# Cross-network tower on one core: the ahead-of-time store and pair load of each chunk moved from SP's DMA queue to ACT's

## The chip, the cores and the metric

One core of a Trainium2 chip runs the whole kernel. The metric is device time in microseconds of one execution. TensorE is called PE here, VectorE DVE, ScalarE ACT, GpSimd POOL, SyncE SP. A "q" behind a name (SPq, ACTq) is that engine's sequencer, which waits on semaphores and issues DMAs.

## The reference, cut to what matters

A batch of 512 samples looks up 39 fields of 16 components each (x). Three layers of a compressed interaction network follow, then a small dense tower. Each layer multiplies x with a hidden map h field by field and contracts the products with weights:

```
e = stack([tbl_f[ids[:, f]] for f in range(39)], axis=1)        # (512, 39, 16)
h = x = e
for i, (W, b) in enumerate(zip(Ws, bs)):                        # three layers, 128 channels
    z = einsum('bfd,bgd->bfgd', x, h)
    cur = relu(einsum('bfgd,fgl->bld', z, W.reshape(F0, Fk, 128)) + b)
    h, direct = cur[:, :64], cur[:, 64:]      # last layer: all 128 are direct
# concat of the direct parts, summed over the 16 components, then dense layers 272-512-256-1
```

## The kernel before

**Chunks and steps.** The batch is cut into 16 chunks of 32 samples, so a chunk has 512 columns (32 samples by 16 components). A step c does layer 1 of chunk c, then layer 0 of chunk c+1, then layer 2 of chunk c; layer 0 of chunk 0 is done ahead of step 0. Layers 1 and 2 have 20 tiles of 128 rows (two fields by 64 hidden channels), layer 0 has 7 tiles of 117 rows (three distances by 39 fields).

**Units.** Tiles go in pairs, called units, of three kinds, in an order written by hand in KINDS: layer 1 is NSDSNSDSNN, layer 0 is SDSN, layer 2 is NNSDNSHDSNN (H is a half tile). DVE makes the product of every unit (`product`, line 602). An N unit goes to PE as it is (`whole`). An S or D unit is split first: ACT copies the high part (`z_hi`, line 502), then POOL (S, line 321) or DVE (D, line 611) subtracts it for the low part (`z_lo`), and PE does three passes. ACT also drains the accumulators: `hidden` is the relu that the next layer's products read, `direct` the one that is summed. `x_to_psum` (line 488) copies a chunk's x into PSUM for layer 0.

**How x gets into place.** POOL gathers the rows of a chunk with ten indirect DMAs into `looked_up` (two buffers, line 310), the first five counted by `gathered_early`, the rest by `gathered_late`. Five DMAs store them to `x_scratch` in DRAM, transposed to 60 rows of 512 columns: three that need the early gathers (two of 128x5 pieces of 64 bytes, line 359, and one of 32 pieces, line 367), two that need the late ones. All five count on `x_stored`. From the scratch, three loads fill `pair_x` for layer 0 (117 rows each): x itself, 2 KB a row (line 386, `x_f_loaded`), part 0 of two tiles, 4 KB a row, and part 1 of five tiles, 10 KB a row (line 375, `pair_x_loaded`): 351 rows and 1.92 MB in all. `pair_x` has one buffer. Fifteen loads fill `field_x` for layers 1 and 2 (line 395), in five parts of three loads (64, 32 and 32 rows of 8 KB): 640 rows and 5.24 MB. `field_x` has two buffers.

**SP's order.** SP issues all of that on its own queue. For each step s it goes through this list, for chunk s.c+2, in which each wait stands ahead of all that follows:

```
store_x(s.c + 2)
sp.wait_ge(x_stored[s.u], (s.turn + 2) * STORE_INC)
sp.wait_ge(*layer0_made(s.c + 1))      # pair_x is free: layer 0 of step s has been multiplied
for part in range(2):
    load_pair_x(s.c + 2, part)
# five parts of field_x; each waits for the layer-2 unit of step s that read that part last
```

The pair_x of chunk c+2 is read by DVE in layer 0 of step c+1 and the field_x of chunk c+2 in layer 1 of step c+2. Part 0 of pair_x is read by the first unit of layer 0 (S), part 1 by the second (D, `zp<-pair_x`). ACT issues DMAs at the start only, for ids, biases and weights.

Of the kernel before, what the change touches and what calls it, by code (L numbers as in the profile page):

```python
# [5 lines left out]
BATCH, FIELDS, DIM = 512, 39, 16  # L6
# [5 lines left out]
CHUNK_B = 32  # L12
COLS = CHUNK_B * DIM
CHUNKS = BATCH // CHUNK_B

LANES = P // CHUNK_B
GATHERS = -(-FIELDS // LANES)
# [74 lines left out]
AHEAD_GATHERS = 7  # L92
GATHERS_AFTER = (1, 1, 1, 1, 1, 2, 1, 1, 1)
X_TO_PSUM = 8


class Ring:
# [56 lines left out]
def build(nc, ids, bases, table, w0a, w0b, w1, w2, cin_b, dense, wt1, wt2, wt3, bt1, bt2, out):  # L154
    ctx = ExitStack()
    with ctx:
# [135 lines left out]
        def layer0_made(c):  # L292

            if c == 0:
                return first_z_ready, len(LAYER[0])
            return made(STEPS[c - 1], LAYER[0][-1])

        block = ctx.enter_context(nc.Block())


# [47 lines left out]

        @block.sync
        def _(sp):  # L350
            def store_x(c):

                u, turn = c % 2, c // 2

                def store(first_row, j0, j1, lanes):
                    n = lanes * CHUNK_B
                    dst = bass.AP(x_dram.tensor, (c * ROWS_X + first_row) * COLS,
                                  [[DIM, n], [LANES * COLS, j1 - j0], [1, DIM]])
                    sp.dma_start(dst, looked_up[0:n, u, j0:j1, :]).then_inc(x_stored[u], 16)  # L359

                sp.wait_ge(gathered_early[u], (turn + 1) * 16 * WRAP_GATHERS)
                store(1, 0, WRAP_GATHERS, LANES)
                store(1 + FIELDS, 0, WRAP_GATHERS, LANES)
                j, lane = divmod(HALF, LANES)
                assert j < WRAP_GATHERS
                dst = bass.AP(x_dram.tensor, c * ROWS_X * COLS, [[DIM, CHUNK_B], [1, DIM]])
                sp.dma_start(dst, looked_up[lane * CHUNK_B:(lane + 1) * CHUNK_B, u, j, :]).then_inc(x_stored[u], 16)  # L367
                sp.wait_ge(gathered_late[u], (turn + 1) * 16 * (GATHERS - WRAP_GATHERS))
                store(1 + WRAP, WRAP_GATHERS, GATHERS - 1, LANES)
                store(1 + (GATHERS - 1) * LANES, GATHERS - 1, GATHERS, LAST_LANES)  # L370

            def load_tiles(c, t0, t1, loaded):
                src = bass.AP(x_dram.tensor, (c * ROWS_X + 1 + t0) * COLS,
                              [[COLS, FIELDS], [TILES0 * COLS, PER_TILE], [1, (t1 - t0) * COLS]])
                sp.dma_start(pair_x[:, t0:t1].rearrange("p t c -> p (t c)"), src).then_inc(loaded, 16)  # L375

            def load_pair_x(c, part):

                t0, t1 = ((0, UNIT), (UNIT, TILES0))[part]
                if c == 0 and part == 1:  # L380
                    load_tiles(c, t0, t0 + UNIT, pair_x_loaded[part])
                    load_tiles(c, t0 + UNIT, t1, first_rest_loaded)
                    return
                if part == 0:
                    src = bass.AP(x_dram.tensor, (c * ROWS_X + 1) * COLS, [[COLS, FIELDS], [0, PER_TILE], [1, COLS]])
                    sp.dma_start(pair_x[:, TILES0], src).then_inc(x_f_loaded, 16)
                load_tiles(c, t0, t1, pair_x_loaded[part])

            def load_field_x(c, u, part):

                t0, n = part * PART * UNIT, PART * UNIT
                for first, end, row in BLOCKS:
                    src = bass.AP(x_dram.tensor, (c * ROWS_X + row + t0) * COLS, [[0, end - first], [1, n * COLS]])
                    dst = field_x[first:end, u, t0:t0 + n]
                    sp.dma_start(dst.rearrange("p t c -> p (t c)"), src).then_inc(field_x_loaded[u][part], 16)  # L395

            def load_top():

                for dst, src in ((wt1_sb, wt1[0:2 * P].rearrange("(k p) n -> p k n", p=P)),
                                 (wt1d_sb, wt1[2 * P:2 * P + DENSE]), (dense_sb, dense),  # L400
                                 (wt2_sb, wt2.rearrange("(k p) n -> p k n", p=P)),
                                 (wt3_sb[:], wt3), (bt1_sb[:], bt1), (bt2_sb[:], bt2)):
                    sp.dma_start(dst, src).then_inc(top_loaded, 16)

            store_x(0)
            sp.wait_ge(x_stored[0], STORE_INC)
            for part in range(2):
                load_pair_x(0, part)

            sp.wait_ge(first_rest_loaded, PAIR_X_INC)  # L410
            for part in range(FIELD_PARTS):
                load_field_x(0, 0, part)
                if part == FIRST_PARTS - 1:
                    store_x(1)


            sp.wait_ge(x_stored[1], STORE_INC)
            sp.wait_ge(x_in_psum, 1)
            sp.wait_ge(*layer0_made(0))
            for part in range(2):  # L420
                load_pair_x(1, part)

            sp.wait_ge(w_hi_ready, 3)
            sp.wait_ge(w_lo_ready, 3)
            sp.wait_ge(first_z_used, 1)
            for part in range(FIELD_PARTS):
                load_field_x(1, 1, part)

            for s in STEPS[:-2]:
                store_x(s.c + 2)  # L430
                sp.wait_ge(x_stored[s.u], (s.turn + 2) * STORE_INC)

                sp.wait_ge(*layer0_made(s.c + 1))
# [21 lines left out]
        def _(act):  # L455
# [71 lines left out]
            def finish_layer2(s):  # L527
# [3 lines left out]
                    act.wait_ge(summed2, s.c)  # L531
                relu(direct2[:], acc_of(2, s)[:], cin_b_sb[:, 2:3]).then_inc(drained[2], 1)

            x_to_psum(0)
# [302 lines left out]
```

## Time and profile before

| | |
|---|---|
| median of 3 runs | 656.14 us (654.67 to 662.38) |
| the profiled execution | 654.77 us, of which 653.0 us are the span that the trace shows |
| PE, DVE, POOL, ACT busy | 93%, 83%, 76%, 50% of the span |
| granted PE clock | 0.992 of full speed on average |
| SP's DMA queue (q1) | 117.67 MB in 53748 packets, busy 74.6% of 16 engines |
| ACT's DMA queue (q10) | 3.63 MB, 1.6% |
| POOL's DMA queue (q0) | 1.29 MB, 1.8% |

The span is the time from the first to the last instruction; the other 1.8 us of the execution lie around it. A busy share is an average over start, steps and end, so a step has to be looked at by itself. DMA-issuing instructions are shown on SPq or ACTq with their duration, and do not count as busy.

### The profile page before, as it was taken

Reading aid. Unit: us, or ns where it says so; the run is one execution under the profiler, and the core shown is the slowest. Engines: PE = TensorE matmul, PEld = TensorE weight load, DVE = VectorE, ACT = ScalarE, POOL = GpSimd, SP = SyncE. Lnnn points to the kernel's source line nnn. Section 1 sums busy time; section 2 is a strip of 40 time slices with the busy share of each in tenths; the row PEclk is TensorE's granted clock in tenths of the full one; section 3 lists DMA queues with packets and bytes.
Section 4 is the critical chain, followed back from the end, with each engine's and each line's share of the span. In section 5 each row is a group of like instructions: output and inputs, shape, how many; then the busy total and the mean of one; then the engine's idle time right before and its main releaser. Section 6 shows DMA issues by size and latency. Waiting matters only on the chain.

```text
span 653.0 us, 6277 instructions
## 1 busy us (share of the span) xinstructions
PE 604.8 (93%) x1990; PEld 365.3 (56%) x1990; DVE 543.8 (83%) x526; ACT 328.5 (50%) x382; POOL 493.4 (76%) x307
## 2 busy tenths in 40 slices
PE   0277899999999999999999999999999999999998
PEld 0034556565566656665665665565656665666553
DVE  2236897979899898989899898989898989999550
ACT  4132554554564655556546555455555556555313
POOL 5765688887888889897989887898979884656230
PEclk9988899999999999999999999999999999999999
DMA  6589959698897979796979969697979979695000
GB/s 229 129 231 247 232 153 235 155 237 200 209 241 186 261 182 232 186 245 153 219 155 229 201 159 228 171 245 180 233 164 232 211 183 241 176 220 141 0 1 0
DMA packets 59881, 122.97 MB, mean 188 GB/s; under 512 B 40024, under 2 KB 43096, under 8 KB 47597
## 3 DMA queue, kind: packets, MB, share of 16 engines
q1 hardware_dynamic: 53748, 117.67, 74.6%
q0 software_dynamic: 5120, 1.29, 1.8%
q10 hardware_dynamic: 980, 3.63, 1.6%
q8 instruction: 15, 0.25, 0.2%
q14 instruction: 18, 0.15, 0.1%
HBM read 120.58 MB, written 1.97 MB: 188 GB/s over the span
## 4 chain that ended last, share of the span: by engine, by line
PE 27%; SPq 26%; POOL 11%; DMA 10%; issue 10%; ACT 7%; DVE 7%; ACTq 0%; POOLq 0%; DVEq 0%
PE acc L684 24%; SPq L359 10%; SPq L367 7%; POOL z_lo L321 7%; SPq L395 6%; DMA pair_x<-x_scratch 5%; DMA x_scratch<-looked_up 5%; POOL looked_up L310 4%; ACT z_hi L502 4%; DVE whole L602 3%; ACT hidden L480 3%; DVE z L602 2%; SPq L375 1%; PE acc L712 1%; PE zp L766 1%
## 5 line engine op out<-in xcount | busy, mean ns | idle before, releaser
L321 POOL TENSOR_TENSOR z_lo<-z,z_hi 128x1024 fp32r<-128x1024 f32 x142 | 339.9, 2395 | 101.8 <-ACT z_hi L502 99.2
L684 PE MATMUL acc<-whole,w_whole 128*128 128x512 f32 (+1 forms) x542 | 252.1, 600 | 0.0
L502 ACT ACTIVATE z_hi<-z 128x1024 fp32r<-128x1024 f32 x142 | 150.4, 1059 | 188.1 <-DVE z L602 151.1
L602 DVE TENSOR_TENSOR whole<-field_x,hidden 128x1024 f32<-128x1024 f32 x144 | 162.8, 1147 | 32.5 <-ACT hidden L480 26.4
L310 POOL DMA_INDIRECT looked_up<-in_table,rows_all x160 | 152.8, 955 | 30.7 <-issue 25.7
L684 PE MATMUL acc<-z_hi,w_hi 128*128 128x512 f32 (+1 forms) x442 | 171.5, 469 | 2.1 <-ACT z_hi L502 2.1
L684 PEld LDWEIGHTS acc<-whole,w_whole 128*128 128x128 f32 (+1 forms) x542 | 102.1, 191 | 103.9 <-issue 96.8
L684 PE MATMUL acc<-z_lo,w_hi 128*128 128x512 f32 (+1 forms) x442 | 143.5, 406 | 11.8 <-DVE z_lo L611 5.9
L684 PE MATMUL acc<-z_hi,w_lo 128*128 128x512 f32 (+1 forms) x442 | 138.6, 395 | 0.0
L602 DVE TENSOR_TENSOR z<-field_x,hidden 128x1024 f32<-128x1024 f32 x112 | 135.0, 1205 | 0.0
L684 PEld LDWEIGHTS acc<-z_hi,w_hi 128*128 128x128 f32 (+1 forms) x442 | 84.2, 191 | 53.0 <-issue 33.9
L502 ACT ACTIVATE z_hi<-zp 128x1024 fp32r<-128x1024 f32 (+1 forms) x79 | 81.0, 1026 | 55.4 <-DVE zp L602 48.3
L684 PEld LDWEIGHTS acc<-z_lo,w_hi 128*128 128x128 f32 (+1 forms) x442 | 78.8, 189 | 47.6 <-POOL z_lo L321 21.7
L611 DVE TENSOR_TENSOR z_lo<-zp,z_hi 128x1024 fp32r<-128x1024 f32 (+1 forms) x79 | 95.6, 1210 | 0.0
L684 PEld LDWEIGHTS acc<-z_hi,w_lo 128*128 128x128 f32 (+1 forms) x442 | 83.7, 189 | 18.9
L602 DVE TENSOR_TENSOR zp<-field_x,hidden 128x1024 f32<-128x1024 f32 x64 | 77.8, 1215 | 1.8 <-DMA field_x<-x_scratch 1.8
L480 ACT ACTIVATE hidden<-acc,cin_b_sb 64x512 f32<-64x512 f32 x64 | 41.5, 649 | 39.5 <-PE acc L684 24.8
L602 DVE TENSOR_TENSOR zp<-pair_x,x_psum 117x1024 f32<-117x1024 f32 x15 | 18.4, 1225 | 27.8 <-DMA pair_x<-x_scratch 27.8
L480 ACT ACTIVATE direct<-acc,cin_b_sb 64x512 f32<-64x512 f32 (+1 forms) x48 | 32.9, 686 | 13.8 <-PE acc L712 13.0
L718 PE MATMUL acc<-field_x 117*128 117x512 f32 x14 | 9.4, 844 | 29.3 <-DVE field_x L668 29.3
L602 DVE TENSOR_TENSOR z<-pair_x,x_psum 117x1024 f32<-117x1024 f32 x30 | 36.2, 1207 | 0.0
L617 DVE TENSOR_REDUCE sums<-direct 128x32 f32<-128x512 f32 x32 | 20.4, 673 | 8.0 <-ACT direct L480 8.0
(46 smaller groups left out, 134.5 us busy)
## 6 DMA issues: line engine op xcount, KB each, us to landing
field_x<-x_scratch SPq DMA_DIRECT2D x80, 512.0 KB, 15.6
field_x<-x_scratch SPq DMA_DIRECT2D x160, 256.0 KB, 17.8
pair_x<-x_scratch SPq DMA_DIRECT2D x15, 1170.0 KB
pair_x<-x_scratch SPq DMA_DIRECT2D x17, 468.0 KB
pair_x<-x_scratch SPq DMA_DIRECT2D x16, 234.0 KB
field_x<-in_w ACTq DMA_DIRECT2D x2, 1280.0 KB, 9.6
looked_up<-in_table,rows_all POOLq DMA_INDIRECT x160, 7.8
x_scratch<-looked_up SPq DMA_DIRECT2D x32, 40.0 KB, 21.2
```

Of the source, the lines that this page charges most:

```text
L310: pool.indirect_dma_start(looked_up[0:n, u, j], None, table, bass.IndirectOffsetOnAxis(ap=rows_all[0:n, at:at + 1], axis=0),).then_inc((ga ...
L321: nc.gpsimd.tensor_tensor(z_lo[at, LO.slot(s.c, unit), 0:unit.n], z[at, Z.slot(s.c, unit), 0:unit.n], z_hi[at, HI.slot(s.c, unit), 0:unit. ...
L359: sp.dma_start(dst, looked_up[0:n, u, j0:j1, :]).then_inc(x_stored[u], 16)
L367: sp.dma_start(dst, looked_up[lane * CHUNK_B:(lane + 1) * CHUNK_B, u, j, :]).then_inc(x_stored[u], 16)
L395: sp.dma_start(dst.rearrange("p t c -> p (t c)"), src).then_inc(field_x_loaded[u][part], 16)
L480: return nc.scalar.activation(dst, src, ACT.Relu, bias=bias)
L502: nc.scalar.activation(z_hi[at, slot, 0:unit.n], src, ACT.Copy).then_inc(hi_ready, 1)
L602: nc.vector.tensor_tensor(dst, x, h, ALU.mult).then_inc(ready, 1)
L611: nc.vector.tensor_tensor(z_lo[at, LO.slot(s.c, unit), 0:unit.n], zp[at, ZP.slot(s.c, unit), 0:unit.n], z_hi[at, HI.slot(s.c, unit), 0:uni ...
L617: nc.vector.tensor_reduce(out=sums[:, k, cols], in_=src.rearrange("p (b d) -> p b d", d=DIM), axis=AX.X, op=ALU.add).then_inc(summed, 1)
L684: done = nc.tensor.matmul(dst, w[at, k], v[at, k], start=start and k == 0, stop=stop and k == unit.n - 1)
L718: done = nc.tensor.matmul(first_acc[:], staged[0][:, t], first_z[:, t], start=t == 0, stop=t == TILES0 - 1)
```

## The change

The five stores and three pair_x loads of chunks 2 to 15 are issued by ACT, on ACT's DMA queue, in between its own work of step c: the three early stores after unit 8 of layer 1 (an N unit; ahead of `x_to_psum`), the two late ones after unit 4 of layer 2 (N; behind the drain of layer 0), the three loads after unit 9 of layer 2 (N). Their waits move along: ACT waits for the gathers, for `x_stored` and for `layer0_made`. SP keeps chunks 0 and 1 whole, and all loads of field_x. Ahead of each chunk's field_x it still waits for `x_stored`. `store_x`, `load_tiles` and `load_pair_x` are the same functions as before, moved out of SP's block and with the queue as an argument. The core of the diff:

```diff
+EARLY_ROWS, LATE_ROWS, LOAD_PAIRS = 8, 4, 9
...
+        def store_x(q, c, early, late):
...
+            if early:
+                q.wait_ge(gathered_early[u], (turn + 1) * 16 * WRAP_GATHERS)
+                store(1, 0, WRAP_GATHERS, LANES)
+                store(1 + FIELDS, 0, WRAP_GATHERS, LANES)
...
+            if late:
+                q.wait_ge(gathered_late[u], (turn + 1) * 16 * (GATHERS - WRAP_GATHERS))
+                store(1 + WRAP, WRAP_GATHERS, GATHERS - 1, LANES)
+                store(1 + (GATHERS - 1) * LANES, GATHERS - 1, GATHERS, LAST_LANES)
...
             for s in STEPS[:-2]:
-                store_x(s.c + 2)
                 sp.wait_ge(x_stored[s.u], (s.turn + 2) * STORE_INC)
-
-                sp.wait_ge(*layer0_made(s.c + 1))
-                for part in range(2):
-                    load_pair_x(s.c + 2, part)
                 for part in range(FIELD_PARTS):
...
+            def load_chunk_ahead(s, unit):
+
+                if s.c + 2 >= CHUNKS:
+                    return
+                if unit is LAYER[1][EARLY_ROWS]:
+                    store_x(act, s.c + 2, True, False)
+                if unit is LAYER[2][LATE_ROWS]:
+                    store_x(act, s.c + 2, False, True)
+                if unit is LAYER[2][LOAD_PAIRS]:
+                    act.wait_ge(x_stored[s.u], (s.turn + 2) * STORE_INC)
+
+                    act.wait_ge(*layer0_made(s.c + 1))
+                    for part in range(2):
+                        load_pair_x(act, s.c + 2, part)
...
                 for i, unit in enumerate(s.units()):
                     high_part(s, unit)
+                    load_chunk_ahead(s, unit)
                     if i == X_TO_PSUM and s.more:
                         x_to_psum(s.c + 1)
```

On SP, one chunk before: the five stores, the three pair_x loads, then field_x (the first loads of it).

```order
L359 DMA x_scratch<-looked_up 128x5x16 [waits gathered_early1]
L359 DMA x_scratch<-looked_up 128x5x16
L367 DMA x_scratch<-looked_up 32x16
L359 DMA x_scratch<-looked_up 128x4x16 [waits gathered_late1]
L359 DMA x_scratch<-looked_up 96x16
L386 DMA pair_x<-x_scratch 117x1x512 [waits whole_ready,x_stored1]
L375 DMA pair_x<-x_scratch 117x1x1024
L375 DMA pair_x<-x_scratch 117x1x2560
L395 DMA field_x<-x_scratch 64x2048 [waits half_ready,whole_ready]
L395 DMA field_x<-x_scratch 32x2048 x2
L395 DMA field_x<-x_scratch 64x2048 [waits zp_ready]
L395 DMA field_x<-x_scratch 32x2048 x2
```

On SP, the same chunk after: field_x alone, ten rows for its fifteen loads.

```order
L398 DMA field_x<-x_scratch 64x2048 [waits half_ready,whole_ready,x_stored1]
L398 DMA field_x<-x_scratch 32x2048 x2
L398 DMA field_x<-x_scratch 64x2048 [waits zp_ready]
L398 DMA field_x<-x_scratch 32x2048 x2
L398 DMA field_x<-x_scratch 64x2048 [waits z_ready]
L398 DMA field_x<-x_scratch 32x2048 x2
L398 DMA field_x<-x_scratch 64x2048 [waits z_ready]
L398 DMA field_x<-x_scratch 32x2048 x2
L398 DMA field_x<-x_scratch 64x2048 [waits whole_ready]
L398 DMA field_x<-x_scratch 32x2048 x2
```

The eight instructions are gone from there, and the pair_x loads no longer stand ahead of the field_x loads in one queue. On ACT, layer 2 of a step before, from the drain of layer 0 on:

```order
L480 ACTIVATE hidden<-acc,cin_b_sb 64x512 [waits whole_used]
L480 ACTIVATE hidden<-acc,cin_b_sb 64x512
L480 ACTIVATE direct<-acc,cin_b_sb 64x512 [waits summed01]
L502 ACTIVATE z_hi<-z 128x1024 [waits z_ready,split_used]
L502 ACTIVATE z_hi<-zp 128x1024 [waits zp_ready,split_used]
L502 ACTIVATE z_hi<-z 128x1024 [waits z_ready,split_used] x2
L502 ACTIVATE z_hi<-zp 128x1024 [waits zp_ready,split_used]
```

On ACT, the same place after (the last row is already layer 1 of the next step):

```order
L478 ACTIVATE hidden<-acc,cin_b_sb 64x512 [waits whole_used]
L478 ACTIVATE hidden<-acc,cin_b_sb 64x512
L478 ACTIVATE direct<-acc,cin_b_sb 64x512 [waits summed01]
L307 DMA x_scratch<-looked_up 128x4x16 [waits gathered_late0]
L307 DMA x_scratch<-looked_up 96x16
L500 ACTIVATE z_hi<-z 128x1024 [waits z_ready,split_used]
L500 ACTIVATE z_hi<-zp 128x1024 [waits zp_ready,split_used]
L500 ACTIVATE z_hi<-z 128x1024 [waits z_ready,split_used]
L336 DMA pair_x<-x_scratch 117x1x512 [waits whole_ready,x_stored0]
L325 DMA pair_x<-x_scratch 117x1x1024
L325 DMA pair_x<-x_scratch 117x1x2560
L500 ACTIVATE z_hi<-z 128x1024 [waits z_ready,split_used]
```

Two stores have come in ahead of a z_hi, and three loads with their waits behind the last z_hi of layer 2. On ACT, the end of layer 1 after, where before no row stood between the first and the `x_psum` row:

```order
L500 ACTIVATE z_hi<-z 128x1024 [waits z_ready,split_used]
L307 DMA x_scratch<-looked_up 128x5x16 [waits gathered_early0]
L307 DMA x_scratch<-looked_up 128x5x16
L316 DMA x_scratch<-looked_up 32x16
L486 ACTIVATE x_psum<-pair_x 117x512 [waits whole_ready,x_f_loaded]
L500 ACTIVATE z_hi<-z 117x1024 [waits z_ready,split_used]
```

The three early stores now stand between the last z_hi of layer 1 and the copy of x to PSUM.

## Rows read from the trace of the kernel before

**Rows 1.** Windows: length, busy PE, PEld, DVE, ACT, POOL, PEclk, DMA share, GB/s.

```profile
254.75:290.51 35.76, 35.66 (x123) 22.27 (x123) 33.60 (x33) 19.92 (x23) 31.10 (x20) 1.00 0.88 216
...
65.00:77.00 12.00, 9.92 (x29) 6.08 (x28) 8.87 (x9) 5.30 (x7) 7.48 (x6) 0.86 1.02 233
95.00:100.00 5.00, 5.00 (x20) 3.47 (x19) 5.00 (x5) 3.38 (x4) 4.66 (x5) 1.00 0.96 277
105.00:117.00 12.00, 11.35 (x38) 6.83 (x37) 12.00 (x14) 8.38 (x11) 9.45 (x7) 1.00 1.02 234
```

**Rows 2.** Timeline of DVE, a step without DMA waits (idle before, releaser).

```profile
254.75 1.82 DVE L602 TENSOR_TENSOR whole<-field_x,hidden 128x512 f32<-128x512 f32 x2 [2.18 <-ACT hidden L480]
...
283.10 1.21 DVE L602 TENSOR_TENSOR zp<-pair_x,x_psum 117x1024 f32<-117x1024 f32 x1
...
290.51 1.82 DVE L602 TENSOR_TENSOR whole<-field_x,hidden 128x512 f32<-128x512 f32 x2 [2.16 <-ACT hidden L480]
```

**Rows 3.** Timeline of DVE, steps that wait for pair_x.

```profile
72.22 1.82 DVE L602 TENSOR_TENSOR whole<-field_x,hidden 128x512 f32<-128x512 f32 x2 [0.65 <-ACT hidden L480]
...
104.19 1.23 DVE L602 TENSOR_TENSOR zp<-pair_x,x_psum 117x1024 f32<-117x1024 f32 x1 [3.54 <-DMA pair_x<-x_scratch]
...
109.37 1.81 DVE L602 TENSOR_TENSOR whole<-field_x,hidden 128x512 f32<-128x512 f32 x2
...
544.91 1.81 DVE L602 TENSOR_TENSOR whole<-field_x,hidden 128x512 f32<-128x512 f32 x2
```

**Rows 4.** Waits of the whole span: us in total, times, longest.

```profile
DVE zp L602 <- DMA pair_x<-x_scratch: 27.8, 11, 4.4
```

**Rows 5.** Timeline of SP: DMA issues of one chunk, one of another.

```profile
147.82 10.45 SPq L367 DMA_DIRECT2D x_scratch<-looked_up  x1
158.31 0.99 SPq L359 DMA_DIRECT2D x_scratch<-looked_up  x2
164.02 0.88 SPq L386 DMA_DIRECT2D pair_x<-x_scratch  x1
...
166.69 9.03 SPq L395 DMA_DIRECT2D field_x<-x_scratch  x15
...
417.63 0.87 SPq L386 DMA_DIRECT2D pair_x<-x_scratch  x1
```

**Rows 6.** Chain that ended last, pieces in order of time (start, length).

```profile
158.78 5.23 DMA x_scratch<-looked_up
...
165.81 12.15 DMA pair_x<-x_scratch
...
419.42 11.21 DMA pair_x<-x_scratch
```

**Rows 7.** Timeline of ACT, the step of Rows 2.

```profile
262.02 1.06 ACT L502 ACTIVATE z_hi<-z 128x1024 fp32r<-128x1024 f32 x1
...
265.16 1.06 ACT L502 ACTIVATE z_hi<-z 128x1024 fp32r<-128x1024 f32 x1
270.82 1.06 ACT L502 ACTIVATE z_hi<-z 128x1024 fp32r<-128x1024 f32 x1 [4.59 <-DVE z L602]
...
280.66 0.60 ACT L488 ACTIVATE x_psum<-pair_x 117x512 f32<-117x512 f32 x1
```

**Rows 8.** Timelines of POOL and of PE, the same step.

```profile
266.65 2.44 POOL L321 TENSOR_TENSOR z_lo<-z,z_hi 128x1024 fp32r<-128x1024 f32 x1
...
269.14 0.74 PE L684 MATMUL acc<-z_lo,w_hi 128*128 128x512 f32 x2
```

**Rows 9.** DMA issues of the page: count, KB each, median us to landing.

```profile
looked_up<-in_table,rows_all POOLq DMA_INDIRECT x160, 7.8
x_scratch<-looked_up SPq DMA_DIRECT2D x32, 40.0 KB, 21.2
```

**Rows 10.** DMA queues from 11.4 to 12.4 us: packets, MB, share.

```profile
q10 hardware_dynamic: 41, 0.41, 96.3%
q0 software_dynamic: 39, 0.01, 4.1%
```

More of the change, by code:

```diff
@@ L296, in layer0_made, with store, load_tiles, load_pair_x @@
             return made(STEPS[c - 1], LAYER[0][-1])
+        def store_x(q, c, early, late):
+            u, turn = c % 2, c // 2
+            def store(first_row, j0, j1, lanes):
+                n = lanes * CHUNK_B
+                dst = bass.AP(x_dram.tensor, (c * ROWS_X + first_row) * COLS,
+                              [[DIM, n], [LANES * COLS, j1 - j0], [1, DIM]])
+                q.dma_start(dst, looked_up[0:n, u, j0:j1, :]).then_inc(x_stored[u], 16)
+            if early:
+                q.wait_ge(gathered_early[u], (turn + 1) * 16 * WRAP_GATHERS)
+                store(1, 0, WRAP_GATHERS, LANES)
+                store(1 + FIELDS, 0, WRAP_GATHERS, LANES)
+                j, lane = divmod(HALF, LANES)
+                assert j < WRAP_GATHERS
+                dst = bass.AP(x_dram.tensor, c * ROWS_X * COLS, [[DIM, CHUNK_B], [1, DIM]])
+                q.dma_start(dst, looked_up[lane * CHUNK_B:(lane + 1) * CHUNK_B, u, j, :]).then_inc(x_stored[u], 16)
+            if late:
+                q.wait_ge(gathered_late[u], (turn + 1) * 16 * (GATHERS - WRAP_GATHERS))
+                store(1 + WRAP, WRAP_GATHERS, GATHERS - 1, LANES)
+                store(1 + (GATHERS - 1) * LANES, GATHERS - 1, GATHERS, LAST_LANES)
+        def load_tiles(q, c, t0, t1, loaded):
+            src = bass.AP(x_dram.tensor, (c * ROWS_X + 1 + t0) * COLS,
+                          [[COLS, FIELDS], [TILES0 * COLS, PER_TILE], [1, (t1 - t0) * COLS]])
+            q.dma_start(pair_x[:, t0:t1].rearrange("p t c -> p (t c)"), src).then_inc(loaded, 16)
+        def load_pair_x(q, c, part):
+            t0, t1 = ((0, UNIT), (UNIT, TILES0))[part]
+            if c == 0 and part == 1:
+                load_tiles(q, c, t0, t0 + UNIT, pair_x_loaded[part])
+                load_tiles(q, c, t0 + UNIT, t1, first_rest_loaded)
+                return
+            if part == 0:
+                src = bass.AP(x_dram.tensor, (c * ROWS_X + 1) * COLS, [[COLS, FIELDS], [0, PER_TILE], [1, COLS]])
+                q.dma_start(pair_x[:, TILES0], src).then_inc(x_f_loaded, 16)
+            load_tiles(q, c, t0, t1, pair_x_loaded[part])
         block = ctx.enter_context(nc.Block())
@@ L350, in _ @@
         def _(sp):
[L351 to L387, printed above, removed]
             def load_field_x(c, u, part):
@@ L403, in load_top @@
                     sp.dma_start(dst, src).then_inc(top_loaded, 16)
-            store_x(0)
+            store_x(sp, 0, True, True)
             sp.wait_ge(x_stored[0], STORE_INC)
             for part in range(2):
-                load_pair_x(0, part)
+                load_pair_x(sp, 0, part)
             sp.wait_ge(first_rest_loaded, PAIR_X_INC)
@@ L413, in _ @@
                 if part == FIRST_PARTS - 1:
-                    store_x(1)
+                    store_x(sp, 1, True, True)
             sp.wait_ge(x_stored[1], STORE_INC)
@@ L420, in _ @@
             for part in range(2):
-                load_pair_x(1, part)
+                load_pair_x(sp, 1, part)
             sp.wait_ge(w_hi_ready, 3)
@@ L532, in finish_layer2 @@
                 relu(direct2[:], acc_of(2, s)[:], cin_b_sb[:, 2:3]).then_inc(drained[2], 1)
+            def load_chunk_ahead(s, unit):
+                if s.c + 2 >= CHUNKS:
+                    return
+                if unit is LAYER[1][EARLY_ROWS]:
[7 more added lines that the diff above has]
+                        load_pair_x(act, s.c + 2, part)
             x_to_psum(0)
```

## The prediction

> **What bounds the kernel now.** I began with the windows. A step without DMA waits takes 35.76 us, of which PE is busy 35.66 at full clock and DVE 33.60 [rows 1]. PE sets such a step. The timeline of DVE says how much DVE may lag: it begins layer 2 at 254.75 and again at 290.51, and at both places stood idle for 2.18 and 2.16 us until ACT delivered the hidden map [rows 2]. That idle time is a reserve. Where `zp<-pair_x`, the product that needs part 1 of pair_x, came 3.54 us late, layer 2 began without that wait and the step took 109.37 - 72.22 = 37.15 us [rows 3]: lateness first eats the reserve, then lengthens the step. From 72.22 to 544.91 [rows 3] there are 13 steps in 472.69 us, where 13 x 35.76 = 464.9 would do. So 7.8 us are lost to pair_x, out of 27.8 us of waits in 11 places [rows 4]; the reserve swallows the others. This is all that the steady part can give back.
>
> Why pair_x is late stands in SP's timeline and in the chain. SP sits 10.45 us in one small store (its queue is full of field_x loads), the last store lands 5.23 us after its issue, only then come the pair_x loads at 164.02, and part 1 lands 12.15 us after 165.81 [rows 5, 6]. In the stretches that move field_x alone the 16 DMA engines are at a share of 1.02 with 233 and 234 GB/s [rows 1]. A chunk's 5.24 + 1.92 = 7.16 MB take 30.6 us at 234 GB/s, out of a step of 35.76: the DMA engines are nearly as full as PE.
>
> **The change part by part. SP** loses its blocked stores. Nobody waits for SP but through pair_x and field_x, so this is worth at most the 7.8 us. SP still waits for x_stored ahead of field_x.
>
> **The two late stores on ACT** cost 0.99 us of issue when nothing blocks them [rows 5]. They go in just ahead of the z_hi at 262.02, which ACT begins without a pause [rows 7]. Behind it POOL's z_lo ends at 266.65 + 2.44 = 269.09, and PE reads that at 269.14 [rows 8]. So there are 0.05 us of cover, and a PE-bound step would be 0.94 us longer: 14 x 0.94 = 13.2 us. It costs nothing where PE waits for something later in the step anyway, which is my case below.
>
> **The three early stores** are some 1.5 us (three at half of 0.99) ahead of x_psum, which ran from 280.66 to 281.26 [rows 7]. It would end at about 282.8; DVE's first layer-0 product begins a product of 1.2 us ahead of 283.10 [rows 2], so it comes 0.9 us late. The reserve of 2.16 us covers that: I take 0.
>
> **The three pair_x loads on ACT** stand behind the z_hi that ends at 265.16 + 1.06 = 266.22, that is 11.5 us after the start of layer 2 (I write +11.5). Issuing them took SP 166.69 - 164.02 = 2.67 us [rows 5]; ACT's next z_hi is at 270.82, +16.1, after 4.59 us of idle time [rows 7]. So the issue itself is covered if x_stored is reached by +13.4. The late stores begin at 262.02, +7.3; the second goes out half a microsecond later and lands within the 5.23 us of [rows 6], at +13.0 at the latest if the queues are drained. Between +11.5 and +13.0 I take +12.3 for the first pair_x issue.
>
> **What the loads meet** decides. Before, pair_x stands ahead of its chunk's field_x in one queue: from the first issue to the landing of part 1 it took 165.81 + 12.15 - 164.02 = 13.9 us, and 419.42 + 11.21 - 417.63 = 13.0 in another step [rows 5, 6], 13.5 on average. After, SP is released by the same x_stored and issues field_x beside it on its own queue. How two queues share the engines I read from POOL's. A gather lands in 7.8 us, a store that stands behind field_x in SP's queue in 21.2 [rows 9]: a second queue doesn't stand behind the first, it gets turns. While ACT's weight loads ran, 41 packets of its queue (0.41 MB, so 10 KB each: one row) moved beside 39 of POOL's in the same microsecond [rows 10]: about one for one. No row shows SP's and ACT's queues both busy. With equal turns, 351 rows of 8 KB of field_x pass while the 351 rows of pair_x do, 2.88 MB more. At 277 GB/s, the rate of the stretch in which rows of both moved [rows 1], this adds 10.4 us; at 234 it adds 12.3. The lower bound: of the 13.5 us only 1.92 MB / 277 = 6.9 are needed to move pair_x, and if field_x filled all the other 6.6, it would add 10.4 - 6.6 = 3.8. I take 10.4, since its row mixes the same two loads, and land part 1 at 12.3 + 13.5 + 10.4 = +36.2.
>
> The Trainium skill, "DMA: Bandwidth & Descriptors", section "Issuing engines are not separate DMA queues", says the same of the direction: DMAs of all issuers run on the same 16 engines, and a second issuer saves only issue time. The share of 1.02 bears that out.
>
> DVE wants part 1 at 283.10 - 254.75 = +28.35, or with the reserve at +30.5. From that product to the next layer 2 it needs 109.37 - 104.19 = 5.2 us [rows 3]. So the step becomes 36.2 + 5.2 = 41.4 us, 5.6 more than now. PE then idles 5 us in each, which covers the 0.94 of the late stores.
>
> **Sum.** Chunks 2 to 15 are loaded by ACT, so 14 steps: 14 x 5.6 = 78.4 us, less the 7.8 that are lost now. The profiled execution's 654.77 (span 653.0) becomes 725.4. It lies 1.4 under the median of 656.14, so I forecast **727**. Its own range: with 7.1 us added (midway between 3.8 and 10.4) part 1 lands at +32.9, the step is 38.1, and 14 x 2.3 - 7.8 gives 681; with +13.0, 13.9 and 12.3 it lands at +39.2, the step is 44.4, and 14 x 8.6 - 7.8 gives 769. A later x_stored in step 0, where field_x of chunk 1 is still in SP's queue, lies inside that.
>
> **Rival 1, pair_x in time: not slower.** If a queue keeps the engines for a whole load at a turn, three loads of pair_x wait for some three loads of field_x, each a third of 1.05 MB, 1.3 us at 277: part 1 lands at 12.3 + 13.5 + 3.9 = +29.7, inside the reserve. It decides at +30.5, so at 4.7 us of field_x in between. All waits for pair_x vanish: 656.1 - 7.8 = 648; if POOL's late z_lo then comes to bear, 648.3 + 13.2 = 662. For it speaks that rows of two hardware queues side by side are not in the trace; against it the 41 to 39.
>
> The Trainium skill, same page, section "Queues, rings and completion order", has engines go round-robin between queues and drain a whole packet, 9 to 17 descriptors typically, before they switch. By that, nine or more rows of pair_x could pass at one turn and this rival would hold, at 648 to 662. The 41 to 39, with one 10 KB row to a packet, disagrees on the size.
>
> **Rival 2, the order of issue decides across the queues.** In ACT's 2.67 us SP issues 2.67 / 0.60 = 4.5 loads (0.60 from 9.03 / 15 [rows 5]), 1.6 MB, 5.8 us at 277. Part 1 lands at +31.6, the step is 36.8, and 14 x 1.0 - 7.8 = +6: 662. Against it: the gathers overtake field_x.
>
> **Rival 3, ACT gets stuck in its issues** as SP does. If both queues share the room that was full at 147.82, the early stores hold x_psum for 10.45 us; less 2.9 of cover (0.7 to the product and 2.2) that is 7.5 a step: 14 x 7.5 - 7.8 = +97, 753. It decides from 2.9 us of blocked issue on. Against it: ACT's queue holds no field_x, and at 158.31 two stores went into a drained queue in 0.99 us [rows 5].
>
> **How the numbers follow.** Forecast 0.60, rival 1 0.22, rival 2 0.12, rival 3 0.06. A range of 655 to 769 leaves out the lower half of rival 1 and the tail above, less than 0.2. A measurement of this kernel can tell about 2% (13 us, so 669) from no change. Slower: nearly all of the forecast, rival 3 and a piece of rival 2, 0.69. Within 2%: the rest, 0.28. Faster needs 643, more than the 7.8 us there are: 0.03.
>
> **What would show it.** `zp<-pair_x` waits for pair_x in all 14 steps, 7 to 8 us each; the wait of layer 2 for hidden is gone; layer 2 starts 41 us apart; DVE's and PE's shares fall by a tenth; part 1 lands over 20 us after its issue on ACTq while field_x loads on SPq. I am wrong if part 1 lands within 17 us of the first pair_x issue, if layer-2 starts are 36 to 37 us apart, or if ACTq shows stores of several us.

## The result and the profile after

The changed kernel takes 763.27 us (median of 10 runs, 758.82 to 769.52) beside 655.41 for the kernel before (10 runs, 648.10 to 665.06): a ratio of 1.170, interval 1.164 to 1.177. Some executions of a kernel are slower throughout, so the ratios, here and below, are of fast executions alone and not always the quotient of the medians that stand beside them. The profiled execution took 766.23 us, of which 764.4 are the span. That is 111.5 more than the profiled execution before. The forecast was 727, in a range of 655 to 769. So the direction and the range held, but the forecast was 36 us short.

PE's share fell from 93% to 84%, DVE's from 83% to 71%. The waits of the whole span (us in total, times, longest) hold the first surprise:

```profile
ACT x_psum L486 <- issue: 132.8, 14, 14.4
...
DVE z L616 <- ACT x_psum L486: 119.1, 13, 13.7
...
DVE zp L616 <- DMA pair_x<-x_scratch: 17.3, 5, 8.2
```

The wait that the prediction named, `zp` for pair_x, has 5 places here and fewer us than before [rows 4]. In its place DVE's first product of layer 0, `z`, waits for `x_psum`, and ACT is late with `x_psum` because it is issuing. ACT's timeline shows what it issues. The first piece is a step whose layer 2 starts at 243.85, the second one whose layer 2 starts at 338.67:

```profile
254.81 0.82 ACTq L336 DMA_DIRECT2D pair_x<-x_scratch  x1
...
269.15 0.94 ACTq L307 DMA_DIRECT2D x_scratch<-looked_up  x2
270.12 13.21 ACTq L316 DMA_DIRECT2D x_scratch<-looked_up  x1
283.43 0.60 ACT L486 ACTIVATE x_psum<-pair_x 117x512 f32<-117x512 f32 x1 [13.23 <-issue]
...
349.97 0.84 ACTq L336 DMA_DIRECT2D pair_x<-x_scratch  x1
...
365.28 1.21 ACTq L316 DMA_DIRECT2D x_scratch<-looked_up  x1
```

The third early store, the small one of 32 pieces, sits in its issue for 13.21 us. In 12 of the 14 steps it takes 8 to 14 us; the step with 1.21 is one of the two others, and the last step has no early store. DVE's timeline for the same two steps:

```profile
243.85 1.81 DVE L616 TENSOR_TENSOR whole<-field_x,hidden 128x512 f32<-128x512 f32 x2
...
284.06 1.22 DVE L616 TENSOR_TENSOR z<-pair_x,x_psum 117x1024 f32<-117x1024 f32 x1 [12.46 <-ACT x_psum L486]
...
290.38 1.81 DVE L616 TENSOR_TENSOR whole<-field_x,hidden 128x512 f32<-128x512 f32 x2
...
338.67 1.81 DVE L616 TENSOR_TENSOR whole<-field_x,hidden 128x512 f32<-128x512 f32 x2
...
379.39 1.23 DVE L616 TENSOR_TENSOR zp<-pair_x,x_psum 117x1024 f32<-117x1024 f32 x1 [8.17 <-DMA pair_x<-x_scratch]
...
384.58 1.81 DVE L616 TENSOR_TENSOR whole<-field_x,hidden 128x512 f32<-128x512 f32 x2
```

In the first step `z` comes at +40.2, held by the stuck issue, and the step takes 46.53 us. In the second nothing is stuck, and `zp` waits 8.17 us for pair_x, about the 7 to 8 us that were forecast; it comes at +40.7 and the step takes 45.91. So there are two causes that end at nearly the same time and hide each other. The 14 steps take 41.7 to 48.3 us, 44.4 on average.

The two DMA queues from 262.5 to 265 us (packets, MB, share), while field_x (q1, SP) and pair_x (q10, ACT) move side by side:

```profile
q1 hardware_dynamic: 60, 0.36, 70.5%
q10 hardware_dynamic: 49, 0.16, 33.2%
```

0.36 MB in rows of 8 KB are 44 rows of field_x, beside at most 49 of pair_x: about one for one in number, far from it in bytes.

### The profile page after: what moved, and what is told of

Read it like the earlier page. It is cut to its first block, busy times and chain, and to the rows that moved or that the text cites. A ratio compares the mean times of both kernels' runs of the same rounds, so it can differ in the third digit from the quotient of the medians.

```text
span 764.4 us, 6277 instructions
## 1 busy us (share of the span) xinstructions
PE 641.7 (84%) x1990; PEld 389.2 (51%) x1990; DVE 545.4 (71%) x526; ACT 326.9 (43%) x382; POOL 493.3 (65%) x307
## 4 chain that ended last, share of the span: by engine, by line
issue 28%; POOL 21%; DMA 19%; PE 13%; DVE 13%; ACT 4%; SPq 2%; ACTq 1%; POOLq 0%
DMA pair_x<-x_scratch 17%; POOL z_lo L362 13%; PE acc L698 11%; POOL looked_up L351 8%; DVE z L616 5%; DVE z_lo L625 3%; ACT z_hi L500 2%; DVE zp L616 2%; DVE whole L616 2%; PE zp L780 1%; ACT hidden L478 1%; SPq L307 1%; DMA field_x<-x_scratch 1%; DVE sums L631 1%; DVE half L599 1%
## 5 line engine op out<-in xcount | busy, mean ns | idle before, releaser
L698 PE MATMUL acc<-z_hi,w_hi 128*128 128x512 f32 (+1 forms) x442 | 181.1, 494 | 71.2 <-ACT z_hi L500 71.2
L698 PE MATMUL acc<-z_lo,w_hi 128*128 128x512 f32 (+1 forms) x442 | 155.5, 436 | 17.5 <-POOL z_lo L362 11.2
L698 PEld LDWEIGHTS acc<-z_hi,w_hi 128*128 128x128 f32 (+1 forms) x442 | 91.5, 211 | 129.8 <-issue 95.0
L698 PE MATMUL acc<-z_hi,w_lo 128*128 128x512 f32 (+1 forms) x442 | 150.5, 424 | 0.0
L698 PEld LDWEIGHTS acc<-z_lo,w_hi 128*128 128x128 f32 (+1 forms) x442 | 88.2, 209 | 55.5 <-POOL z_lo L362 29.2
L698 PEld LDWEIGHTS acc<-z_hi,w_lo 128*128 128x128 f32 (+1 forms) x442 | 91.9, 208 | 22.3
L486 ACT ACTIVATE x_psum<-pair_x 117x512 f32<-117x512 f32 x16 | 9.6, 601 | 137.9 <-issue 132.8
## 6 DMA issues: line engine op xcount, KB each, us to landing
field_x<-x_scratch SPq DMA_DIRECT2D x80, 512.0 KB, 10.4
field_x<-in_w ACTq DMA_DIRECT2D x2, 1280.0 KB, 10.4
```

Of the source, the lines that this page charges most:

```text
L486: nc.scalar.activation(x_psum[0:ROWS0], pair_x[:, TILES0], ACT.Copy).then_inc(x_in_psum, 1)
L698: done = nc.tensor.matmul(dst, w[at, k], v[at, k], start=start and k == 0, stop=stop and k == unit.n - 1)
```

## The experiments

The theory after the result: (a) pair_x shares turns with field_x, row for row, and lands at +38 to +41; (b) the third early store is stuck in ACT's queue behind the same traffic. Rivals: that (b) alone is the cost, that (a) alone is, or that queues share in another way (by bytes, by whole loads). Edits are against the changed kernel unless said otherwise. The ratios are to the kernel before, run beside them; its medians in the three groups of runs were 660.77 (the first four), 661.09 (the next four) and 659.83 us (the last four).

**1. pair_x back on SP, ahead of field_x; the stores stay on ACT.**

```diff
@@ SP, for each step
                 sp.wait_ge(x_stored[s.u], (s.turn + 2) * STORE_INC)
+                sp.wait_ge(*layer0_made(s.c + 1))
+                for part in range(2):
+                    load_pair_x(sp, s.c + 2, part)
@@ ACT: the block at LOAD_PAIRS is taken out
```

> The three pair_x loads are back on SP, ahead of field_x; ACT keeps the five stores at their places. Theory of turns (pair_x is late because its rows alternate with field_x rows of the other queue, and the early stores block ACT because slowed pair_x rows stand ahead of them in ACT's own queue): pair_x lands 13 to 14 us after its issue, no store blocks ACT for over 2 us, steps of 35.8 to 36.7 us, 648 to 662 us in all. Rival (the stores block whenever the DMA engines are full of field_x, whoever issues pair_x): 8 to 14 us of blocked issue on ACT stay, steps of 42 and more, over 735 us.

690.95 us, ratio 1.057 (1.042 to 1.073): neither number. No product waits for pair_x any more, but the small store is still stuck for 5 to 8 us in 13 steps, with no row of pair_x in ACT's queue. ACT's timeline:

```profile
254.02 5.56 ACTq L316 DMA_DIRECT2D x_scratch<-looked_up  x1
259.69 0.60 ACT L490 ACTIVATE x_psum<-pair_x 117x512 f32<-117x512 f32 x1 [5.59 <-issue]
```

and the queues in just those 5.56 us:

```profile
q1 hardware_dynamic: 241, 1.46, 100.5%
...
q10 hardware_dynamic: 53, 0.00, 1.0%
```

1.46 MB of field_x (178 rows) pass while 53 of the 1280 pieces of the two large stores do. So cause (b) needs field_x only, and alone it is worth some 37 us by the ratio. The 13 steps take 39.35 us on average, 3.6 more than 35.76.

**2. The stores back on SP; pair_x stays on ACT.**

```diff
@@ SP, for each step
+                store_x(sp, s.c + 2, True, True)
                 sp.wait_ge(x_stored[s.u], (s.turn + 2) * STORE_INC)
@@ ACT: the blocks at EARLY_ROWS and LATE_ROWS are taken out
```

> All five stores are back on SP, in front of the chunk's field_x; ACT keeps the three pair_x loads. Theory of turns: no store on ACT, nothing blocks ACT's issue, and yet part 1 lands 24 to 30 us after the first pair_x issue, so zp waits for pair_x in each step; steps of 42 to 48 us, 730 to 800 us in all. Rival (the blocked early store on ACT is the whole cost): 648 to 670 us.

749.53 us, ratio 1.146 (1.132 to 1.160). ACT is never stuck, and the wait for pair_x comes out in full, among the waits of the span:

```profile
DVE zp L613 <- DMA pair_x<-x_scratch: 116.2, 15, 9.8
```

**3. All five stores on ACT together, after unit 4 of layer 2.**

```diff
-                if unit is LAYER[1][EARLY_ROWS]:
-                    store_x(act, s.c + 2, True, False)
                 if unit is LAYER[2][LATE_ROWS]:
-                    store_x(act, s.c + 2, False, True)
+                    store_x(act, s.c + 2, True, True)
```

> Only the place of the three early stores changes: they are issued with the late ones after unit 4 of layer 2, when ACT's queue is drained. Theory of turns: the blocked store ahead of x_psum is gone, but part 1 still lands 24 to 30 us after the first issue, and zp waits for it 8 to 13 us in each step: 740 to 790 us, within 3% of the changed kernel. Rival (the blocked early store is the whole cost): 648 to 670 us.

744.19 us, ratio 1.130 (1.108 to 1.152). With the stuck issue gone (from the second step on) only 19 us of the 108 come back; `zp` waits for pair_x for 113.4 us in 15 places. Cause (a) alone is worth some 85 to 96 us by the ratios of experiments 2 and 3.

**4. field_x in loads of 4 KB rows (ten parts of one unit, not five of two).**

```diff
-PART = 2
+PART = 1
```

> The changed kernel with field_x loaded in ten parts of two tiles (rows of 4 KB, 1,280 of them) in place of five parts of four (rows of 8 KB, 640). Theory of turns, one row for one row: a turn costs pair_x half as much, part 1 lands 17 to 22 us after the first issue and steps are 37 to 40 us, 670 to 715 us in all. Rival (the queues share by bytes, or by whole loads): pair_x lands as late as now, 750 to 775 us.

653.97 us, ratio 0.997 (0.991 to 1.002). Bytes, queues and places are as in the changed kernel; halving the rows of the other queue, and with them the size of its loads, takes all of the loss away, further than either expectation. The queues from 268.7 to 282.2 us, while the pair_x issued at 266.85 moves:

```profile
q10 hardware_dynamic: 386, 1.92, 54.0%
q1 hardware_dynamic: 480, 1.43, 42.9%
```

1.43 MB in rows of 4 KB are 348 rows of field_x, beside 350 of the 351 of pair_x: one for one again, and half the bytes. Turns of a whole load would not give that, since a load of pair_x has 117 rows and one of field_x 64 or 32. What is left of both waits:

```profile
ACT x_psum L486 <- issue: 39.2, 12, 6.0
...
DVE zp L616 <- DMA pair_x<-x_scratch: 5.8, 4, 2.4
```

The small store is still held, for 2 to 4 us, and `zp` comes at +29 to +31 (+35 in the first step): inside the reserve or at its edge.

**5. Experiments 1 and 3 at once.** Both diffs above.

> Both edits of the two runs before at once: the pair_x loads stand on SP ahead of field_x again, and all five stores are issued by ACT after unit 4 of layer 2, so that neither pair_x nor the small early store can come late. Theory of two causes (pair_x shares turns with field_x; the third early store is stuck in its issue): with both taken away nothing is left of the 107 us; zp and z wait for nothing, the steps are 35.8 to 37 us, 645 to 665 us, a ratio of 0.99 to 1.01. Rival, a third cost that was hidden behind these two (the 0.94 us of the stores ahead of a z_hi, or the clock): 665 to 690 us, with steps over 37 us and PE waiting for POOL's z_lo or for ACT's z_hi in layer 2.

665.26 us, ratio 1.014 (1.003 to 1.025), at the border of the two expectations. No product waits for pair_x or for `x_psum`. Twelve of the 14 steps took 35.8 to 37.7 us, but two, from 70.52 and from 441.72, took 42. In just these two the small store is stuck at its new place as well, for 5.77 and 5.03 us, and holds the `z_hi` behind it. ACT's timeline in the second of them:

```profile
446.99 5.03 ACTq L316 DMA_DIRECT2D x_scratch<-looked_up  x1
...
453.86 1.06 ACT L504 ACTIVATE z_hi<-z 128x1024 fp32r<-128x1024 f32 x1 [4.89 <-issue]
```

PE waited 2.63 us for that `z_hi`, and the mean granted clock of the two steps was 0.88 and 0.92. So what the rival foresaw, stores that cost something ahead of a `z_hi`, is there where one of them is stuck. By the ratio all that is left beside the two causes is some 10 us.

**6. Experiments 4 and 3 at once.** Both diffs above.

> field_x in loads of 4 KB rows, and the early stores issued together with the late ones after unit 4 of layer 2; pair_x stays on ACT. Theory of two causes: the 2.2 to 3.9 us of blocked issue that were left with 4 KB rows are gone and x_psum is on time; pair_x still lands at some +30, within the reserve, or a little later since the stores now stand right ahead of it: 645 to 660 us, a ratio of 0.98 to 1.00. Rival, that the early place of the stores was what let pair_x start in time: pair_x is issued at +13 or later, zp waits 1 to 3 us in most steps, 665 to 690 us.

652.14 us, ratio 0.992 (0.988 to 0.996), as expected. It settles two more things. The windows of one step with all five stores on ACT (length, busy PE, PEld, DVE, ACT, POOL, clock, DMA share, GB/s):

```profile
293.05:328.84 35.79, 35.69 (x123) 22.26 (x123) 33.69 (x33) 19.92 (x23) 31.09 (x20) 1.00 0.77 193
```

35.79 us against 35.76 without any store there [rows 1]: the 0.94 us that a PE-bound step was to pay for the late stores are 0.03. ACT's timeline in the next step shows why:

```profile
333.02 1.02 ACT L500 ACTIVATE z_hi<-zp 128x1024 fp32r<-128x1024 f32 x1
333.13 0.94 ACTq L307 DMA_DIRECT2D x_scratch<-looked_up  x2
...
335.41 0.69 ACT L478 ACTIVATE direct<-acc,cin_b_sb 64x512 f32<-64x512 f32 x1
336.12 1.06 ACT L500 ACTIVATE z_hi<-z 128x1024 fp32r<-128x1024 f32 x1
```

In the program the stores stand behind `direct`. They are issued 2.3 us ahead of it, while the activations in between still run: ACT's sequencer is ahead of its datapath, and a short issue lies beside queued work.

**7. Control: the kernel before with 4 KB rows.** The diff of experiment 4 on the kernel before, where all of it stands in one queue.

> The kernel before with field_x in loads of 4 KB rows, all on SP: a control for the run with 4 KB rows. Theory: in one queue the rows go in order, so their size shares out nothing; pair_x is as late as before or later, for twice as many loads of field_x are to be issued: 648 to 675 us, a ratio of 0.99 to 1.02. Rival, that shorter rows are faster in themselves (or let SP out of its blocked issue sooner) and gave the gain of that run: 635 to 647 us.

648.45 us, ratio 0.986 (0.974 to 0.998). The time is at the lower end of the first range, but not for its reason: pair_x was to be as late as before, and from the second step on no product waits for it. SP gets out of its blocked issue sooner, as the rival says in brackets. Its small store takes 2.20 us where it took 10.45 [rows 5], and pair_x goes out at the end of the step before (layer 2 starts at 253.09). SP's timeline:

```profile
243.64 2.20 SPq L367 DMA_DIRECT2D x_scratch<-looked_up  x1
...
252.98 0.88 SPq L386 DMA_DIRECT2D pair_x<-x_scratch  x1
```

So 4 KB rows give the kernel before some 9 to 12 us, by the ratios here and in experiment 12, but the changed kernel 109: the row size matters above all where two queues share the engines.

**8. The small store goes out with the late ones; the two large early stores stay where they were.**

```diff
 def store_x(q, c, early, late):
     if early:                     # the two stores of 128x5 pieces only
-        q.dma_start(dst, looked_up[lane * CHUNK_B:(lane + 1) * CHUNK_B, u, j, :]).then_inc(x_stored[u], 16)
...
     if late:                      # behind the other two
+        q.dma_start(dst, looked_up[lane * CHUNK_B:(lane + 1) * CHUNK_B, u, j, :]).then_inc(x_stored[u], 16)
```

> The kernel after with one edit: the small store of 32 pieces goes out with the late ones, as the third there; the two large early stores stay after unit 8 of layer 1. Theory that the stuck issue is one of room (the two large stores fill ACT's queue, and whatever comes third has to wait until their pieces have gone through at the pace of the rows of field_x): the wait of x_psum for an issue is gone, the small store goes out in under 2 us at its new place, and what is left is pair_x with its turns: zp at +35 to +41 in most steps, 730 to 750 us. Rival, that the small store is slow by its shape (32 pieces from 32 partitions): it is stuck for 5 us or more at its new place also, ahead of a z_hi of layer 2, and the time is 750 to 800 us.

745.72 us, ratio 1.132 (1.113 to 1.152). The small store takes 0.45 us at its new place in 12 of 14 steps, so its shape is not slow, and the large two cost `x_psum` nothing:

```profile
266.34 0.96 ACTq L307 DMA_DIRECT2D x_scratch<-looked_up  x2
267.42 0.60 ACT L486 ACTIVATE x_psum<-pair_x 117x512 f32<-117x512 f32 x1
```

What is left is cause (a) alone, seen cleanly: `zp` comes at +35.2 to +40.8, +37.9 on average, and the 14 steps take 43.05 us on average. The queues from the issue of pair_x at 252.03 to the product that waited for it at 280.06:

```profile
q1 hardware_dynamic: 814, 4.82, 67.1%
q10 hardware_dynamic: 828, 1.94, 29.3%
```

In these 28.03 us 4.82 MB of field_x pass, 588 rows, not the 351 of the prediction. They fall in three parts. The queues up to 256, up to 275 and up to 280.06:

```profile
q1 hardware_dynamic: 186, 1.14, 101.0%
...
q1 hardware_dynamic: 443, 2.61, 58.5%
q10 hardware_dynamic: 619, 1.87, 41.1%
...
q1 hardware_dynamic: 185, 1.07, 72.8%
q10 hardware_dynamic: 209, 0.07, 8.1%
```

First 139 rows of field_x pass and none of pair_x, whose first row moves 4.2 us after its issue. Then 318 rows pass beside 345 of pair_x, about one for one. Last, 131 rows pass while six rows of 10 KB and small pieces are all that moves on ACT's queue.

**9. Experiment 8, and SP issues a chunk's field_x only when its pair_x has landed.** Against experiment 8:

```diff
                 sp.wait_ge(x_stored[s.u], (s.turn + 2) * STORE_INC)
+                sp.wait_ge(pair_x_loaded[1], (s.c + 3) * PAIR_X_INC)
```

> The run with the small store late, and one wait more: SP issues a chunk's field_x only when part 1 of that chunk's pair_x has landed. The queue of pair_x (ACT's) and its place (+10.5) stay as they are; only its company is gone. Theory of turns: the 351 rows of pair_x land some 9 to 14 us after their issue, by +20 to +25, no product waits for them, field_x still comes in time for the next layer 1 (5.24 MB at 234 GB/s are 22.4 us, done by +47): 645 to 670 us, a ratio of 0.98 to 1.01. Rival, that loads from ACT's queue are slow in themselves or come late by their place: zp still waits 6 us or more in most steps, 725 to 750 us. A second rival, that the later field_x becomes the bound: layer 1 waits for field_x, 670 to 720 us.

650.03 us, ratio 0.985 (0.980 to 0.991): the one wait takes 96 us off. Every step but the first takes 35.76 to 35.79 us up to the last two, which are shorter. Queue, place and bytes of pair_x are those of experiment 8; only its company is gone. SP's timeline, with pair_x issued by ACT at 263.55:

```profile
276.50 8.37 SPq L398 DMA_DIRECT2D field_x<-x_scratch  x15
```

field_x goes out 12.95 us after the first issue of pair_x, so this is the most that pair_x needs alone. Its first row moves 1.6 us after the issue. The queue from 266.5 to 272 us, when nothing but pair_x and a gather's few packets move:

```profile
q10 hardware_dynamic: 206, 1.33, 80.3%
```

**10. Experiment 8, with part 1 of pair_x in five loads of 2 KB rows.** Against experiment 8 (not shown: DVE's wait counts the five loads):

```diff
-            load_tiles(q, c, t0, t1, pair_x_loaded[part])
+            for t in range(t0, t1, 1 if part else t1 - t0):
+                load_tiles(q, c, t, t + (1 if part else t1 - t0), pair_x_loaded[part])
```

> The run with the small store late, and part 1 of pair_x in five loads of one tile each (2 KB rows, 585 of them) in place of one load with 117 rows of 10 KB; the same bytes, from the same queue and place, four issues more. Theory of one row for one row: nearly all of field_x passes while pair_x moves, part 1 lands some 4 to 6 us later than in the run with the small store late, 14 x 4 to 6 us on top of its 746: 785 to 830 us. Rival, that the two queues share by bytes: part 1 lands when it did, plus at most the 3 us of four more issues, 740 to 780 us, and a good part of that on ACT's z_hi.

772.87 us, ratio 1.172 (1.165 to 1.179). By its time this fits the sharing by bytes and misses mine. The rows decide otherwise. The queues from 281.6 to 284.1:

```profile
q1 hardware_dynamic: 82, 0.50, 66.0%
q10 hardware_dynamic: 214, 0.14, 25.4%
```

and 5 us later, from 286.6, when field_x has run out:

```profile
q10 hardware_dynamic: 535, 0.57, 77.2%
q1 hardware_dynamic: 15, 0.02, 3.3%
```

While field_x lasts, 0.50 MB of it (61 rows of 8 KB) pass beside 0.14 MB of q10 (at most 68 rows of 2 KB; its other packets are small pieces): about one for one again, nearly 4 to 1 in bytes. When it is gone, q10 moves four times as much. My 4 to 6 us more were wrong since there was little field_x left to lose to: in experiment 8 588 of the 640 rows already pass first. `zp` comes 1.5 us later than there (+39.3 on average), so the 14 steps take 44.5 us on average and not 43.05: 20 us in all, as much as lies between the two profiled spans (768.0 and 748.3). A stuck issue is back too, of the second large store now, since the stores stand behind 468 more rows in ACT's queue:

```profile
275.99 7.06 ACTq L307 DMA_DIRECT2D x_scratch<-looked_up  x2
283.15 0.60 ACT L487 ACTIVATE x_psum<-pair_x 117x512 f32<-117x512 f32 x1 [6.12 <-issue]
```

But it is not what comes last: `zp` waits for pair_x behind it, for 4.5 us or more in all 14 steps, and comes no sooner (+38.1 to +39.1) in the three in which no store is stuck.

**11. Experiment 1, with each large early store in two pieces.** Against experiment 1 (not shown: the waits count seven stores):

```diff
-                store(1, 0, WRAP_GATHERS, LANES)
-                store(1 + FIELDS, 0, WRAP_GATHERS, LANES)
+                for first_row in (1, 1 + FIELDS):
+                    store(first_row, 0, 3, LANES)
+                    store(first_row + 3 * LANES, 3, WRAP_GATHERS, LANES)
```

> The first experiment (pair_x on SP ahead of field_x, stores on ACT, 691 us) with each of the two large early stores in two pieces (three and two gathers), so that the small one is the fifth of five and not the third of three; the bytes and rows are the same. Theory of room (rows in the queue): the four pieces go out in some 0.5 us each, and only the fifth is stuck for 5 to 8 us: 680 to 705 us. Rival of a count (two stores under way, the third waits whatever it is): a piece of the large ones (the third issue) is already stuck for several us, and the time of the small one falls accordingly; the whole is 685 to 720 us.

701.87 us, ratio 1.064 (1.056 to 1.071). ACT's timeline:

```profile
295.80 2.11 ACTq L307 DMA_DIRECT2D x_scratch<-looked_up  x4
297.94 4.10 ACTq L317 DMA_DIRECT2D x_scratch<-looked_up  x1
```

Four issues go out in half a microsecond each and the fifth is stuck. So it is not the number of stores that counts. With the store that is stuck behind 468 more rows (experiment 10) this fits a room counted in rows: some 1280 pieces find room, and what comes next does not until the first have moved.

**12. The control again, with more rounds.** The kernel of experiment 7.

> The control (the kernel before with field_x in 4 KB rows) once more with more rounds, since its steps of 35.8 us show no wait for pair_x: 640 to 655 us, a ratio of 0.97 to 0.995, the 7.8 us that pair_x cost in the kernel before being all that is to be had. Rival, that its gain was a matter of that measurement: a ratio of 0.995 to 1.005.

648.25 us, ratio 0.981 (0.977 to 0.985). Up to the last two, which are shorter, its steps take 35.75 to 35.80 us. This and experiment 9 (650.03) beat both kernels, the one before by 1.5 to 1.9%.

## Why the prediction was right in direction and short in size

**What bounds the kernel: right.** Experiments 9 and 12 bring all steps but the first of 9 and the last two to the 35.76 us of [rows 1] and the whole to 648 to 650; 654.77 less the 7.8 us that were said to be all that there is to gain is 647.0.

**Two queues share by turns, row for row: right, on evidence that did not show it.** Runs that change only the company or the rows show it: pair_x alone takes 12.95 us at most (experiment 9) and 28.03 beside field_x (8); while both move, 318 rows of 8 KB pass beside 345 of pair_x (8), 348 of 4 KB beside 350 (4) and 61 of 8 KB beside at most 68 of 2 KB (10). Rival 1, a whole load at a turn, had some three loads of field_x pass, 128 rows or a few more; 588 rows did. Rival 2, the order of issue, holds for the start alone, as told below. The 41 to 39 packets from which the prediction read its turns [rows 10] do not show them. In that microsecond of the kernel before:

```profile
DMA packets 80, 0.42 MB, mean 418 GB/s; under 512 B 23, under 2 KB 40, under 8 KB 40
```

40 packets are rows of 10 KB; of the other 40, 23 have 4 bytes each. POOL's queue moved 17 pieces of 512 bytes beside those 40 rows. That one for one came out for SP and ACT all the same is in part luck.

The Trainium skill, "DMA: Bandwidth & Descriptors", section "Queues, rings and completion order", gives 9 to 17 descriptors as typical for one turn. Counts over 2.5 us and more on up to 16 engines show equal shares and not how long one turn is, and no run here shows that. What the prediction drew from the page for rival 1, pair_x in time at 648 to 662 us, did not come.

**The turns were priced right; a head start was left out.** The step "with equal turns, 351 rows of 8 KB of field_x pass while the 351 rows of pair_x do ... this adds 10.4" came out: beside field_x 345 rows move from +4.2 to +22.7 us after the issue of pair_x (experiment 8), alone from +1.6 to +9.9 (9), so the turns added 18.5 - 8.3 = 10.2. What failed is that SP "issues field_x beside it", as if both began together. SP begins first, as its timeline in the changed kernel shows:

```profile
252.46 9.65 SPq L398 DMA_DIRECT2D field_x<-x_scratch  x14
```

That is 2.35 us before ACT issued pair_x at 254.81. What SP has issued by then passes first: in experiment 8, in 13 of the 14 steps, the rows of field_x that move before the first row of pair_x are, counted packet by packet and to within 20, the 128 to 224 that SP had issued. This puts the first row at +4.2 in place of +1.6, 2.6 us. The last six rows took 3.6 us there and 1.1 alone, 2.4 more, which no run explains. Together 10.2 + 2.6 + 2.4 = 15.2; measured, 28.03 - 12.95 = 15.1. The early issue (+10.5 in experiment 8, not +12.3) gave part of it back. The sum was +36.2 for the landing, measured +37.9 in experiment 8. The 5.2 us from there to the next layer 2 were right: 43.05 - 37.9 = 5.15. So cause (a) alone gives 14 x 1.7 = 24 us more than forecast in the profile, and 746 in the time where 727 was said.

**The three early stores: the step that failed.** "The reserve of 2.16 us covers that: I take 0" rests on 1.5 us of free issue. The third is stuck for 8 to 14 us in 12 of 14 steps. That is rival 3's mechanism, which had 0.06, at a lower price than its 7.5 us a step where it stands alone: 3.6 in each of 13 steps of experiment 1. The room is not one shared with SP's queue, as rival 3 had it: beside a full field_x the two large stores go out in 0.96 us (experiment 8). ACT's queue holds no field_x, as was said against it, yet its own rows wait for field_x's, and the room for them ends at some 1280 pieces. Beside cause (a) it adds only 763 - 746 = 18 us, since both hold DVE at the same place of the step. So a forecast that had priced both would still have had to take the later of the two and not their sum.

**The late stores: a cost that was not there.** 0.94 us a step in a PE-bound step were measured as 0.03 (experiment 6), since the issue runs beside queued activations. That holds as long as no store is stuck there: two steps of experiment 5 lost 6 us each. In the forecast this term was hidden anyway.

**What should be seen, and was.** The waits of `zp` were forecast in 14 steps and are there in 5, since `z` waits ahead of it; layer-2 starts were to be 41 us apart and are 44.4; PE's share fell by a tenth as said, DVE's by a seventh; part 1 lands over 20 us after its issue, as said (28.03 in experiment 8); and the sign that was to show me wrong, stores of several us on ACTq, is there.

**Open:** how many rows a queue takes exactly; why the first pieces of a store get through so late behind field_x (53 beside 178 rows, experiment 1), while elsewhere they pass faster than rows do (some 130 beside 61, experiment 10), so that "row for row" is shown for rows of 2 to 10 KB alone; why the last rows of pair_x trail; and why one early store of the changed kernel took only 1.21 us.

## What to carry to other kernels

Here two DMA queues share the engines row for row, so the queue with the shorter rows gets the smaller part of the bytes, and what was issued first has a head start: moving an urgent load from the head of one queue to a queue of its own takes its priority away. Keep it ahead in the same queue, or hold the bulk load back until it has landed (96 us here), or cut the bulk load into shorter rows (109 us here). An engine that computes may issue DMAs for next to nothing while there is room in its queue, but here, with 1280 small pieces on the way, the next issue stopped all that stood behind it.

## What the runs showed of the hardware that was not expected

- A load of 117 rows keeps the 16 DMA engines busy at 80.3% when it moves alone (experiment 9), as 13 would (81.3%). And its packets beyond the rows are 13 for each of three loads: from 263.55 to 276.5 there ACT's queue moved 390 packets for 351 rows, so 39 others.
  The Trainium skill, "DMA: Bandwidth & Descriptors", section "Why a DMA increments its semaphore by 16 and not by 1", has a DMA use the largest number of engines up to 16 that divides the slowest dimension on both sides; for 39 and 117 that is 13, and the trace agrees.
- ACT's sequencer issued a store 2.3 us ahead of an activation that stands before it in the program (333.13 against 335.41).
- PE's granted clock in the step from 243.85 on, in windows of the changed kernel (columns as in [rows 1]):

```profile
276.00:281.00 5.00, 2.68 (x7) 0.89 (x5) 0.00 (x0) 0.00 (x0) 0.00 (x0) 1.00 0.89 222
...
283.50:286.00 2.50, 0.00 (x0) 0.00 (x0) 1.94 (x2) 1.15 (x2) 0.00 (x0) 0.50 0.75 165
```

After a stall of 7.9 us PE comes back at 0.50, the 1.2 GHz level. That makes PE's work in this step 38.29 us, not 35.66. It does not set the end of the step: `zp` begins at 285.20, and the next layer 2 follows after 290.38 - 285.20 = 5.18 us, as in [rows 3].
